# Linear attention's front: decays as rows, spread by TensorE for the first head, keys ahead of values, values' turns in step 0

## The chip, the cores and the metric

One Trainium2 chip; the program runs on eight of its cores, each on two of the 16 sequences of the batch, without talking to each other. The metric is the device time in microseconds of the slowest core.

## What is computed

Two post-norm layers, 256 wide. The first is softmax attention and a SiLU-gated feed-forward. The second is a gated delta-rule attention with 16 key heads and 32 value heads of 128, then a feed-forward with 4-bit weights. Around the edit the reference says:

```python
qkv_conv = _silu(conv(einsum('bsh,ch->bcs', hidden_states, W_qkv)))
q, k = _l2norm(q) * scale, _l2norm(k)
g = -jnp.exp(A_log) * jax.nn.softplus(a + dt_bias)      # a = hidden_states W_a
beta = jax.nn.sigmoid(b)                                 # b = hidden_states W_b
# per step t: state = state * exp(g_t); delta = (v_t - state k_t) * beta_t; state += k_t delta; o_t = state q_t
```

## The kernel before

`linear_attention` handles one key head (two value heads, two sequences: four combinations) at a time as products of 128 by 128 blocks. Every engine runs its own hand-written queue: a `front()`, then `step(n)` for n = 0 to 14, then `ending()`, joined by semaphores only. In `step(n)` head n (`now`) has its triangular matrix inverted in seven levels (`level_left`, `mask`, `level_right`, `keep_x`, `keep_t`), head n+1 (`ahead`) is projected, convolved and normed up to its matrices, head n-1 (`solving`) is solved and head n-2 (`output`) leaves. So the front prepares head 0 as `ahead` does, and step 0 has neither a head to solve nor one to put out.

The front first makes the decays of all heads (class `Decays`). TensorE projects a and b token by token (L806, weights split in two rounded parts), ScalarE and VectorE take softplus and exponentials, TensorE turns the result (L813), VectorE makes sums of decays (`vector_products`), SyncE stores these rows to DRAM (`sync_store`, L795 and L797) and loads them back spread over all partitions (L1039), once per head. VectorE's four `scan`s (L1463) turn them with GpSimd's `seeds` (L1069, beta on a diagonal) into decay matrices, GpSimd's `off_diagonal` (L1100) adds the third block.

Beside that TensorE projects K, Q, V0, V1 (`project`, L1698), ScalarE scales (L1218), VectorE adds three lags (`conv`, L1455), ScalarE takes `silu` (L1258). Squares (L1087), `sums` (L1710), `norms`, `rnorm`, `rk_cast` (L1725) and `unit_k` (L1467) norm the keys; `keys` (L1747, L1748) multiplies them with keys and queries, and VectorE's `matrices` (L1477) multiplies these with the decay matrices. `m16` (L1151) rounds the key part for the inversion, which `level_left(0)` (L1836) starts. `turn_v` and `keep_v` (L1282, L1283) lay the values out as rows. `identities` (L1571) fills the seven level matrices, `first_t` (L1547) the first inverse. Banks of PSUM: 0 for `level_left`, 1 and 2 for `level_right`, 3 for the solver, 4 to 7 for projections.

## Time and profile before

| | us |
|---|---|
| median of 3 runs | 751.59 (751.24 to 751.84) |
| the profiled execution | 751.02 |
| its span, core 4 (the slowest; others 743.8 to 748.2) | 749.0 |
| of it up to the linear attention | 114 |
| its front | 35.0 |
| step 0 | 30.4 |
| steps 1, 2 and on | 28.9, then 31.2 each |

The profile is of one execution. A timeline row gives the start and length of an instruction on its engine, and in brackets how long the engine was idle before it and which instruction released it.

### The profile page before, as it was taken

The numbers are of one execution on the slowest core, as the hardware profiler recorded it, in microseconds if no ns is written. First come the engines' busy times: TensorE is split into PE (matmuls) and PEld (weight loads), VectorE is DVE, ScalarE is ACT, GpSimd is POOL, SyncE is SP. The second block draws the span as 40 slices with busy tenths as digits, with TensorE's granted clock in tenths as the row PEclk, the third lists the DMA queues.
The fourth block names the chain that finished last, engine by engine and source line by source line (L and its number), as shares of the span: only waits on it lengthen the run. The fifth ranks groups of instructions, "written<-read, shape, count | busy, mean of one in ns | idle before, by whom it ended". The sixth has DMA issues, their size and how long they took to land. (4 is left out here: it accounts for less than half of the span.)

```text
span 749.0 us, 15801 instructions; the slowest of 8 cores (743.8 to 749.0 us)
## 1 busy us (share of the span) xinstructions
PE 661.2 (88%) x6089; PEld 563.8 (75%) x6089; DVE 536.2 (72%) x966; ACT 434.0 (58%) x988; POOL 387.3 (52%) x394
## 2 busy tenths in 40 slices
PE   6996967478989999999999999999999999759995
PEld 4763755357878888788887888878888788658885
DVE  2684354777787988879888798887988874655554
ACT  2442514255776767767677686776867765424441
POOL 2341512354376666666666667666676564344440
PEclk9998886778999999999999999999999999959998
DMA  8700000534133140421505324043140214800000
GB/s 249 253 1 1 1 0 3 87 72 85 25 76 51 51 101 5 97 50 52 100 5 96 40 62 100 7 95 57 44 100 10 63 30 86 112 1 1 1 0 29
DMA packets 23625, 43.09 MB, mean 58 GB/s; under 512 B 4864, under 2 KB 11648, under 8 KB 22784
## 3 DMA queue, kind: packets, MB, share of 16 engines
q1 hardware_dynamic: 23280, 41.83, 26.1%
q8 instruction: 49, 0.80, 0.4%
q10 hardware_dynamic: 272, 0.26, 0.1%
q14 instruction: 24, 0.20, 0.1%
HBM read 41.46 MB, written 0.62 MB: 56 GB/s over the span
## 5 line engine op out<-in xcount | busy, mean ns | idle before, releaser
L1455 DVE SCALAR_TENSOR_TENSOR conv_out<-delta_banks,taps_head,conv_out 128x510 f32<-128x510 f32 (+2 forms) x192 | 139.5, 740 | 6.2 <-ACT conv_out L1218 3.8
L1537 DVE TENSOR_TENSOR y<-delta_banks,c_level 128x512 f16<-128x512 f32 x112 | 77.7, 694 | 48.6 <-PE delta_banks L1836 48.3
L1477 DVE TENSOR_TENSOR delta_matrices<-delta_banks,decay 128x768 f32<-128x768 f32 x64 | 58.0, 948 | 12.9 <-PE delta_banks L1748 12.9
L1218 ACT ACTIVATE conv_out<-delta_banks,taps_head 128x512 f32<-128x512 f32 x64 | 43.8, 685 | 36.8 <-PE delta_banks L1698 36.7
L1117 POOL TENSOR_TENSOR y_cols_low<-XT,y_cols_high 128x1024 fp32r<-128x1024 f32 x14 | 33.1, 2366 | 54.3 <-ACT y_cols_high L1254 54.3
L1337 ACT ACTIVATE x<-delta_banks 128x512 f16<-128x512 f32 x80 | 47.3, 591 | 21.1 <-PE delta_banks L1854 21.0
L1698 PE MATMUL delta_banks<-XT_high,w_kqv_high 128*128 128x512 f32 x128 | 56.7, 443 | 1.9 <-POOL w_kqv_low L1076 1.9
L1853 PEld LDWEIGHTS delta_banks<-y,t 128*128 128x128 f16 x640 | 41.8, 99 | 16.4 <-DVE y L1537 8.2
L1342 ACT ACTIVATE t<-delta_banks 128x512 f16<-128x512 f32 x80 | 48.1, 601 | 10.1 <-PE delta_banks L1854 10.1
L1853 PE MATMUL delta_banks<-y,t 128*128 128x64 f16 x640 | 50.1, 195 | 4.1 <-DVE y L1537 4.1
L1698 PE MATMUL delta_banks<-XT_high,w_kqv_low 128*128 128x512 f32 x128 | 52.2, 408 | 0.0
L1698 PE MATMUL delta_banks<-XT_low,w_kqv_high 128*128 128x512 f32 x128 | 52.1, 407 | 0.0
L1854 PE MATMUL delta_banks<-t,y 128*128 128x64 f16 x640 | 49.6, 194 | 0.0
L1087 POOL TENSOR_TENSOR qk_squares<-conv_out 128x512 f32<-128x512 f32 x32 | 33.4, 1043 | 27.9 <-ACT conv_out L1258 27.9
L1463 DVE TENSOR_TENSOR_SCAN decay<-decays_spread,decay_seeds 128x256 f32<-128x256 f32 x64 | 45.2, 713 | 1.7 <-DMA decays_spread<-decay_scratch 1.7
L1076 POOL TENSOR_TENSOR w_kqv_low<-w_kqv_head,w_kqv_high 128x1024 fp32r<-128x1024 f32 x16 | 43.7, 2732 | 1.7 <-ACT w_kqv_high L1225 1.7
L567 POOL TENSOR_TENSOR f_gate_up_weights<-f_values,delta_matrices 128x512 f32<-128x512 fp8e4 x16 | 23.1, 1443 | 41.0 <-DVE f_down_low L549 28.5
L1258 ACT ACTIVATE conv_out<-conv_out 128x512 f32<-128x512 f32 x64 | 40.2, 630 | 3.7 <-DVE conv_out L1455 3.7
L1854 PEld LDWEIGHTS delta_banks<-t,y 128*128 128x128 f16 x640 | 42.0, 99 | 0.2
L1121 POOL TENSOR_TENSOR o_gain<-o_gain_in,c_mhalf 128x8 f32<-128x8 f32 x14 | 23.2, 1659 | 29.8 <-DVE o_gain_in L1485 29.7
L1795 PE MATMUL delta_banks<-w_out_high,y_cols_high 128*128 128x256 f32 x120 | 35.0, 291 | 2.6 <-DVE y_cols_low L1520 2.6
L1555 DVE TENSOR_TENSOR residual<-delta_banks,v_rows 128x512 fp32r<-128x512 f32 x32 | 22.0, 687 | 20.7 <-PE delta_banks L1874 20.7
(244 smaller groups left out, 2149.2 us busy)
## 6 DMA issues: line engine op xcount, KB each, us to landing
decays_spread<-decay_scratch SPq DMA_DIRECT2D x16, 768.0 KB, 9.0
w_kqv_head<-in_w_in SPq DMA_DIRECT2D x16, 512.0 KB, 10.5
w_z_head<-in_w_in SPq DMA_DIRECT2D x16, 256.0 KB, 9.0
w_out_head<-in_w_out SPq DMA_DIRECT2D x15, 256.0 KB, 9.6
up_words<-in_pg SPq DMA_DIRECT2D x1, 1024.0 KB, 9.7
up_words<-in_pu SPq DMA_DIRECT2D x1, 1024.0 KB, 12.1
up_words<-in_pd SPq DMA_DIRECT2D x1, 1024.0 KB, 14.4
delta_matrices<-in_sg SPq DMA_DIRECT2D x8, 128.0 KB, 6.4
```

The source lines that it names most:

```text
L1076: g.tensor_tensor(wL[:, :, :], w[:, :, :], wH[:, :, :], ALU.subtract).then_inc(s["kqv_low"], 1)
L1218: a.activation(cv[:, ct, :], bank[:, PB[ct], :], ACT.Copy, scale=cw[:, m % 2, ct, 3:4]).then_inc(s["conv_scaled"], 1)
L1258: a.activation(cv[:, ct, :], cv[:, ct, :], ACT.Silu).then_inc(s["silu_done"], 1)
L1337: a.activation(halves(flat(X16), lv, 0), packed(bank[:, XB[0], :], lv), ACT.Copy).then_inc(s["x_kept"], 1)
L1342: a.activation(halves(flat(T16), lv, 1), packed(bank[:, XB[1], :], lv), ACT.Copy).then_inc(s["t_kept"], 1)
L1455: v.scalar_tensor_tensor(acc[:, :, lag:256], raw[:, :, 0:256 - lag], cw[:, m % 2, ct, 3 - lag:4 - lag], acc[:, :, lag:256], ALU.mult, ALU. ...
L1463: v.tensor_tensor_scan(D[:, k, 0:256], aspread[:, k, 0:256], seed[:, k, :], 0.0, ALU.mult, ALU.add).then_inc(s["scanned"], 1)
L1477: v.tensor_tensor(MP2[:, m % 3, 2 * b:2 * b + 2, part, :], bank[:, keys_bank(m, b, part), 0:384].unsqueeze(1).to_broadcast([P, 2, 384]), D ...
L1537: v.tensor_tensor(Y16[:, lv, :, :].rearrange("p g (b two s) -> p g b two s", two=2, s=1 << lv)[:, :, :, 0, :], bank[:, YB, :].rearrange("p ...
L1698: ins = t.matmul(bank[:, PB[ct], :], a[:, kk, ct * P:ct * P + P], b[:, kk, :], start=kk == 0 and k == 0, stop=kk == 1 and k == 2)
L1853: t.matmul(packed(bank[:, XB[0], o:o + 64], lv), T16[:, g, blocks[k]], halves(Y, lv, 0), start=True, stop=True)
L1854: last = t.matmul(packed(bank[:, XB[1], o:o + 64], lv), Y, halves(T16[:, g, blocks[k]], lv, 1), start=True, stop=True)
```

## The change

Decays: a and b are now projected as rows, one 32-row column group of TensorE per token tile, from unsplit float32 weights, in two parts; bias and rate come as columns. The decay rows need no turn; beta does. For head 0 the rows are spread by 12 TensorE matmuls with a broadcast column of the identity as weights, into banks 0, 2, 3 and 7; the scans read them there, ScalarE keeps the third part of each. The DRAM store stays, for heads 1 on, and its load for head 0 goes. Head weights 0 and 1 are split in a K, Q half (`kq_high`, `kq_low`) and a V half. Of the sums, K's are taken in the front, Q's in step 0. Keys come before the queries' keys, `m16(0)` waits for two products. Into step 0 go: one matrices product, V0's and V1's `conv` and `silu`, V1's scaling, `turn_v`, `keep_v` and five `identities`.

The diff, cut to its core:

```diff
@@ -778,117 +778,105 @@
...
+    def tensor_project(self, pe, part):
+        for k, x in enumerate((self.XH, self.XL)):
+            for kk in range(2):
+                for tile in range(self.NT):
+                    last = self.nc.tensor.matmul(self.bank[tile * 32:tile * 32 + 32, part, 0:P], self.w[:, kk, part * 32:part * 32 + 32],
+                                                 x[:, kk, tile * P:tile * P + P].bitcast(F32), start=k == 0 and kk == 0, stop=k == 1 and kk == 1)
+        last.then_inc(self.s["b_projected" if part else "a_projected"], 1)
     def tensor_turn(self, pe):
...
+        pe.wait_ge(self.s["vector"], 6)
+        self.nc.tensor.transpose(self.bank[:, 1, P:2 * P], self.beta, self.c["ident"][:, :]).then_inc(self.s["b_turned"], 1)
+    def tensor_spread(self, pe, banks, done):
+        pe.wait_ge(self.s["vector"], 4)
+        for k, bank in enumerate(banks):
+            b, j = divmod(k, 2)
+            for piece, (tt, kind) in enumerate(((0, 0), (1, 0), (1, 1))):
+                r = (2 * b + tt) * 32 + j
+                last = self.nc.tensor.matmul(self.bank[:, bank, piece * P:piece * P + P], self.c["ident"][:, r:r + 1].to_broadcast([P, P]),
+                                             self.rows[:, kind, :], start=True, stop=True)
+            last.then_inc(done, 1)
...
     def scalar_decays(self, act):
...
+        act.wait_ge(self.s["vector"], 2)
+        act.wait_ge(self.s["scalar"], 1)
+        self.nc.scalar.activation(self.rows[:, 0, :], self.ln, ACT.Exp, scale=self.col[:, 2:3]).then_inc(self.s["scalar"], 1)
...
+    def scalar_keep_beta(self, act):
+        act.wait_ge(self.s["b_turned"], 1)
+        self.nc.scalar.activation(self.nbeta[:, :, :], self.bank[:, 1, P:2 * P].rearrange("p (t h) -> p t h", t=self.NT), ACT.Copy).then_inc(self.s["scalar"], 1)
...
@@ -965,6 +953,7 @@
...
+        SB = (YB, XB[1], WB, PB[V1])
...
@@ -1022,6 +1011,8 @@
...
+                    if i <= 2:
+                        sp.wait_ge(s["kq_low"], i)
...
@@ -1033,9 +1024,10 @@
...
-                if i < NH:
-                    if i:
-                        sp.wait_ge(s["off_done"], i * 2)
+                if 0 < i < NH:
+                    if i == 1:
+                        sp.wait_ge(decays.s_scratch, 16 * (NT + NT // 2))
+                    sp.wait_ge(s["off_done"], i * 2)
...
@@ -1061,7 +1053,7 @@
...
-                    pool.wait_ge(decays.s["vector"], 6)
+                    pool.wait_ge(decays.s["scalar"], 7)
...
@@ -1073,7 +1065,12 @@
...
+                cols = slice(256 if m < 2 else 0, 512)
+                g.tensor_tensor(wL[:, :, cols], w[:, :, cols], wH[:, :, cols], ALU.subtract).then_inc(s["kqv_low"], 1)
+            def kq_low(m):
+                pool.wait_ge(s["kq_high"], m + 1)
+                g.tensor_tensor(wL[:, :, 0:256], w[:, :, 0:256], wH[:, :, 0:256], ALU.subtract).then_inc(s["kq_low"], 1)
...
@@ -1143,7 +1140,7 @@
...
-                pool.wait_ge(s["mp_done"], m * 4 + 3)
+                pool.wait_ge(s["mp_done"], m * 4 + 3 if m else 2)
...
@@ -1158,12 +1155,13 @@
                 kqv_low(0)
+                square(0, 0)
                 seeds(0)
...
                 rnorm(0)
...
+                off_diagonal(0, 0)
+                kq_low(1)
+                off_diagonal(0, 1)
+                square(0, 1)
                 m16(0)
                 kqv_low(1)
...
@@ -1222,7 +1220,19 @@
...
+            def kq_high(m):
+                if m:
+                    act.wait_ge(s["kqv_loaded"], m * 16)
+                    act.wait_ge(s["proj"], m * 4 - 2)
+                a.activation(wH[:, :, 0:256], w[:, :, 0:256], ACT.Copy).then_inc(s["kq_high"], 1)
+            def keep_spread(k):
+                act.wait_ge(s["first_spread"], k + 1)
+                a.activation(aspread[:, k, 256:384], bank[:, SB[k], 256:384], ACT.Copy).then_inc(s["first_kept"], 1)
...
@@ -1256,6 +1266,21 @@
...
+            def keep_first_sums(which):
+                part = slice(64 * which, 64 * which + 64)
+                act.wait_ge(s["ss_done" if which else "k_sums"], 1)
+                a.activation(ssr[part, :], bank[part, WB if which else PB[K], 0:256], ACT.Copy).then_inc(s["ss_kept" if which else "k_sums_kept"], 1)
+            def first_norms(which):
+                act.wait_ge(s["ss_turned" if which else "k_sums_turned"], 1)
+                sums = bank[:, WB if which else PB[K], 256:384].rearrange("p (t b r) -> p t b r", t=2, b=2)[:, :, :, 0]
+                if which == 0:
+                    a.activation(norm[:, :].rearrange("p (b t) -> p t b", b=2), sums, ACT.Identity, bias=c["eps6"][:, 0:1]).then_inc(s["norm_done"], 1)
+                else:
+                    a.activation(qadd[:, 0, :, :, :], sums.unsqueeze(3).to_broadcast([P, 2, 2, 2]), ACT.Identity, scale=128e-6, bias=c["eps10"][:, 0:1]).then_inc(s["qadd_done"], 1)
...
@@ -1342,33 +1367,43 @@
             def front():
...
+                kq_high(0)
+                decays.scalar_rate(act)
+                decays.scalar_logs(act)
+                decays.scalar_decays(act)
                 kqv_high(0)
...
+                scale_out(0, K)
                 decays.scalar_beta(act)
...
+                a.preload_act_table(ACT.Silu)
                 scale_out(0, Q)
...
                 silu(0, K)
+                for k in range(2):
+                    keep_spread(k)
+                decays.scalar_keep_beta(act)
+                for k in range(2, 4):
+                    keep_spread(k)
+                keep_first_sums(0)
+                first_norms(0)
+                silu(0, Q)
                 scale_out(0, V0)
...
+                kq_high(1)
             def step(n):
...
+                if n == 0:
+                    scale_out(0, V1)
+                    kqv_high(1)
+                    keep_first_sums(1)
                 ahead(scale_out, K)
                 solving(keep_first, 0)
+                if n == 0:
+                    first_norms(1)
+                    silu(0, V0)
                 ahead(scale_out, Q)
+                if n == 0:
+                    silu(0, V1)
+                    for half in range(2):
+                        keep_v(0, half)
                 now(keep_x, 1)
                 ahead(silu, K)
                 now(keep_t, 1)
...
@@ -1457,10 +1492,13 @@
...
+                if m == 0:
+                    dve.wait_ge(s["first_kept"], k + 1)
+                elif k == 0:
+                    dve.wait_ge(s["spread"], m * 16)
...
+                v.tensor_tensor_scan(D[:, k, 0:256], aspread[:, k, 0:256] if m else bank[:, SB[k], 0:256], seed[:, k, :], 0.0, ALU.mult, ALU.add).then_inc(s["scanned"], 1)
...
@@ -1565,39 +1610,45 @@
...
             def front():
...
+                dve.wait_ge(s["kq_high"], 1)
+                v.tensor_tensor(wL[:, :, 0:256], w[:, :, 0:256], wH[:, :, 0:256], ALU.subtract).then_inc(s["kq_low"], 1)
+                decays.vector_over(dve)
+                decays.vector_soft(dve)
+                decays.vector_products(dve)
                 identities(0)
+                for lag in (1, 2, 3):
+                    conv(0, K, lag)
+                decays.vector_beta(dve)
+                for lag in (1, 2, 3):
+                    conv(0, Q, lag)
+                for k in range(3):
+                    scan(0, k)
+                unit_k(0)
+                scan(0, 3)
+                for b in range(2):
+                    first_matrices(b, 0)
                 identities(1)
...
+                first_matrices(0, 1)
             def step(n):
...
                 now(mask, 0)
                 now(first_t)
+                if n == 0:
+                    first_matrices(1, 1)
+                    for lag in (1, 2, 3):
+                        conv(0, V0, lag)
                 output(gain_input)
                 now(mask, 1)
+                if n == 0:
+                    for lag in (1, 2, 3):
+                        conv(0, V1, lag)
+                    for lv in (2, 3):
+                        identities(lv)
                 ahead(conv, K, 1)
                 ahead(conv, K, 2)
                 ahead(conv, K, 3)
...
@@ -1605,6 +1656,9 @@
...
+                if n == 0:
+                    for lv in (4, 5, 6):
+                        identities(lv)
...
@@ -1685,18 +1739,54 @@
...
+                if m == 1 and ct in (K, V0):
+                    pe.wait_ge(s["kq_low" if ct == K else "kqv_low"], 2)
+                elif ct == K:
                     pe.wait_ge(s["kqv_low"], m + 1)
-                if ct in (K, Q) and m:
-                    pe.wait_ge(s["mp_done"], m * 4)
-                elif m:
+                if ct in (K, Q):
+                    pe.wait_ge(s["mp_done"], m * 4 if m > 1 else 1 if ct == K else 3)
+                else:
                     pe.wait_ge(s["v_kept"], m * 2 - (1 if ct == V0 else 0))
                 for kk in range(2):
                     for k, (a, b) in enumerate(((wH, XH), (wH, XL), (wL, XH))):
                         ins = t.matmul(bank[:, PB[ct], :], a[:, kk, ct * P:ct * P + P], b[:, kk, :], start=kk == 0 and k == 0, stop=kk == 1 and k == 2)
                 ins.then_inc(s["proj"], 1)
+            def project_first(ct):
+                if ct == K:
+                    pe.wait_ge(s["kq_high"], 1)
+                elif ct == V0:
+                    pe.wait_ge(s["kqv_high"], 1)
+                elif ct == V1:
+                    pe.wait_ge(s["scanned"], 4)
+                for kk in range(2):
+                    for k, (a, b) in enumerate(((wH, XH), (wH, XL), (wL, XH))):
+                        if k == 2 and ct in (K, V0):
+                            pe.wait_ge(s["kq_low" if ct == K else "kqv_low"], 1)
+                        ins = t.matmul(bank[:, PB[ct], :], a[:, kk, ct * P:ct * P + P], b[:, kk, :], start=kk == 0 and k == 0, stop=kk == 1 and k == 2)
+                ins.then_inc(s["proj"], 1)
+            def first_sums(which):
+                pe.wait_ge(s["sq_done"], which + 1)
+                pe.wait_ge(s["conv_done"], K + 1)
+                if which == 0:
+                    pe.wait_ge(s["ones"], 1)
+                for b in range(2):
+                    o = 32 * (2 * which + b)
+                    last = t.matmul(bank[o:o + 32, WB if which else PB[K], 0:256], ones[:, :], sq[:, which, b * 256:b * 256 + 256], start=True, stop=True)
+                last.then_inc(s["ss_done" if which else "k_sums"], 1)
+            def turn_first_sums(which):
+                part = slice(64 * which, 64 * which + 64)
+                pe.wait_ge(s["ss_kept" if which else "k_sums_kept"], 1)
+                for tt in range(2):
...
@@ -1747,6 +1838,19 @@
...
+            def first_keys(b, part):
+                if part == 0 and b == 0:
+                    pe.wait_ge(s["k_unit"], 1)
+                    pe.wait_ge(s["scanned"], 2)
+                elif part:
+                    pe.wait_ge(s["silu_done"], Q + 1)
+                o = b * 256
+                rhs = cv[:, Q, :] if part else kn[:, :]
+                parts = bank[:, keys_bank(0, b, part), 0:384].rearrange("p (s t) -> p s t", s=3)
+                t.matmul(parts[:, 0:3:2, :], kn[:, o:o + P], rhs[:, o:o + 256].rearrange("p (s t) -> p s t", s=2), start=True, stop=True)
+                t.matmul(parts[:, 1, :], kn[:, o + P:o + 256], rhs[:, o + P:o + 256], start=True, stop=True).then_inc(s["first_keys"], 1)
...
@@ -1841,6 +1945,8 @@
...
+                    if n == 0:
+                        pe.wait_ge(s["mp_done"], 4)
...
@@ -1855,19 +1961,21 @@
             def front():
...
+                decays.tensor_project(pe, 0)
+                project_first(K)
+                decays.tensor_project(pe, 1)
+                project_first(Q)
+                decays.tensor_spread(pe, SB, s["first_spread"])
                 decays.tensor_turn(pe)
...
+                first_sums(0)
+                turn_first_sums(0)
+                project_first(V0)
                 rk_cast(0)
...
+                first_keys(0, 0)
+                first_keys(1, 0)
+                first_keys(0, 1)
+                first_keys(1, 1)
+                project_first(V1)
...
@@ -1941,11 +2049,18 @@
                 now(level_left, 0)
+                if n == 0:
+                    first_sums(1)
                 ahead(project, K)
                 now(level_left, 1)
                 solving(first, 0)
+                if n == 0:
+                    turn_first_sums(1)
                 ahead(project, Q)
                 now(level_right, 1)
+                if n == 0:
+                    for half in range(2):
+                        turn_v(0, half)
                 solving(residual, 0)
                 ahead(project, V0)
                 solving(correction, 0)
...
@@ -2074,8 +2189,8 @@
...
-                      (ab_rows[:, 0:2, :], a["rows"].to_broadcast([P, 2, 32]))]
+            later += [(ab_cols[32 * k:32 * k + 32, r:r + 1], a["rows"][0, r:r + 1, :].rearrange("r h -> h r")) for r in range(2) for k in range(4)]
...
```

## Rows read from the trace of the kernel before

**Rows 1.** Busy time by stretch, core 4: length, then each engine's busy us (instructions), clock, DMA.

```profile
114.00:149.03 35.03, 22.39 (x87) 17.40 (x88) 21.03 (x38) 13.78 (x26) 10.79 (x15) 0.67 0.27 46
149.03:179.47 30.44, 23.06 (x206) 17.75 (x206) 22.48 (x29) 14.54 (x28) 14.08 (x16) 0.72 0.41 71
240.00:300.00 60.00, 57.35 (x601) 50.35 (x601) 50.93 (x77) 43.35 (x104) 39.17 (x39) 1.00 0.25 58
```

**Rows 2.** Timeline of TensorE, front: start us, us, what [idle before <-releaser].

```profile
116.41 0.64 PE L806 MATMUL delta_banks<-w_ab_high,XT_high 128*128 128x64 f32 x2 [3.90 <-ACT w_ab_high L819]
...
121.55 0.77 PE L1698 MATMUL delta_banks<-XT_high,w_kqv_high 128*128 128x512 f32 x1
122.12 0.63 PE L1698 MATMUL delta_banks<-XT_low,w_kqv_high 128*128 128x512 f32 x1
...
125.96 0.63 PE L1698 MATMUL delta_banks<-XT_low,w_kqv_high 128*128 128x512 f32 x1
...
127.99 0.39 PE L1698 MATMUL delta_banks<-XT_low,w_kqv_high 128*128 128x512 f32 x1
...
149.03 0.41 PE L1836 MATMUL delta_banks<-ident,m 128*128 128x64 f16 x8 [3.88 <-POOL m L1151]
```

**Rows 3.** Timeline of ScalarE, front.

```profile
114.75 1.28 ACT L818 ACT_TABLE_LOAD   x1 [1.12 <-PEq L507]
...
122.99 0.40 ACT L836 ACTIVATE qk_squares<-qk_squares,c_one 128x128 f32<-128x128 f32 x1
...
145.25 1.08 ACT L1283 ACTIVATE v_rows<-delta_banks 128x512 f32<-128x512 f32 x2
```

**Rows 4.** Timeline of VectorE, front.

```profile
129.43 6.64 DVE L1455 SCALAR_TENSOR_TENSOR conv_out<-delta_banks,taps_head,conv_out 128x510 f32<-128x510 f32 x9
...
138.48 0.69 DVE L1467 TENSOR_TENSOR k_unit<-delta_banks,conv_out 128x512 f32<-128x512 f32 x1 [2.08 <-PE delta_banks L1725]
139.09 1.42 DVE L1571 COPY y<-ident 128x1024 f16<-128x1024 f16 x4
142.21 2.81 DVE L1463 TENSOR_TENSOR_SCAN decay<-decays_spread,decay_seeds 128x256 f32<-128x256 f32 x4 [1.70 <-DMA decays_spread<-decay_scratch]
144.94 3.52 DVE L1477 TENSOR_TENSOR delta_matrices<-delta_banks,decay 128x768 f32<-128x768 f32 x4
```

**Rows 5.** Timeline of GpSimd, front.

```profile
117.51 2.36 POOL L1076 TENSOR_TENSOR w_kqv_low<-w_kqv_head,w_kqv_high 128x1024 fp32r<-128x1024 f32 x1 [1.70 <-ACT w_kqv_high L1225]
...
129.84 1.23 POOL L1069 TENSOR_SCALAR_AFFINE_SELECT decay_seeds<-neg_beta_cols 128x512 f32<-128x512 f32 x2
...
147.75 1.23 POOL L1151 TENSOR_SCALAR_AFFINE_SELECT m<-delta_matrices 128x512 f16<-128x512 f32 x2 [2.03 <-DVE delta_matrices L1477]
```

**Rows 6.** Timeline of TensorE, step 0: the sums in four column groups, and the next.

```profile
163.07 0.64 PE L1710 MATMUL delta_banks<-qk_squares,ones_cols 128*32 128x256 f32 x8 [0.21 <-POOL qk_squares L1087]
163.64 0.41 PE L1836 MATMUL delta_banks<-x,m 128*128 128x64 f16 x8
```

**Rows 7.** Timeline of TensorE, front: keys' pairs.

```profile
140.67 1.06 PE L1747 MATMUL delta_banks<-conv_out,k_unit 128*128 128x256 f32 x2
...
141.95 1.06 PE L1747 MATMUL delta_banks<-k_unit 128*128 128x256 f32 x2
```

**Rows 8.** SyncE's stores of the decays, and landing of all 15 loads of L1026.

```profile
128.41 2.84 SPq L795 DMA_DIRECT2D decay_scratch<-decay_rows  x4
...
DMA to landing us min/median/max: 5.6/10.4/12.4
```

**Rows 9.** Timeline of VectorE, step 0: third mask.

```profile
161.47 0.68 DVE L1537 TENSOR_TENSOR y<-delta_banks,c_level 128x512 f16<-128x512 f32 x1
```

**Rows 10.** Timeline of VectorE: `first_t` of steps 0 and 1, core 0, then core 3.

```profile
148.58 1.53 DVE L1547 TENSOR_TENSOR t<-m,pair_columns 128x1024 f16<-128x1024 f16 x1
...
177.29 0.68 DVE L1547 TENSOR_TENSOR t<-m,pair_columns 128x1024 f16<-128x1024 f16 x1
...
148.80 1.73 DVE L1547 TENSOR_TENSOR t<-m,pair_columns 128x1024 f16<-128x1024 f16 x1
...
181.59 0.68 DVE L1547 TENSOR_TENSOR t<-m,pair_columns 128x1024 f16<-128x1024 f16 x1
```

## What it does to the time, predicted

> **What bounds the kernel now.** I read the busy time by stretch first [rows 1]. In the steady steps (240 to 300 us) TensorE is busy 57.35 of 60 us at the full clock: nothing that is edited here runs there. The edit touches the 35.03 us from the start of the linear attention (114 us) to the first recurrence of step 0 (149.03), where no engine reaches two thirds, and step 0 itself (30.44 us, TensorE 23.06, VectorE 22.48, clock 0.72). Both are chains of waits: what is saved in them, every later instruction starts earlier by, as the steps follow each other in fixed queues. So the sum is two numbers: when step 0's first `level_left` starts, and how long step 0 then takes.
>
> Then I read the front by engine, backwards. `level_left(0,0)` starts at 149.03, released by GpSimd's `m16` [rows 2]; that (1.23 us) starts at 147.75, behind the third of four `matrices` products [rows 4, 5]; these start at 144.94 behind four scans, which start at 142.21 behind the decays' way through DRAM [rows 4]. That way begins with SyncE's stores at 128.41 [rows 8]. Ahead of them lie 48 matmuls for the decays' inputs, then the K and Q projections, from 116.41 at half clock [rows 2]. The other branch, norms to `k_unit` (138.48) to the keys at half clock (their third pair starts at 141.95) [rows 4, 7], ends nearly as late. So taking away the DRAM trip alone is worth its wait, 1.70 us [rows 4], and the keys' branch must get early too; the change does both.
>
> **The front, step by step.** All times are of core 4.
> - Start. TensorE now needs nothing of the decays' weights: it starts with ScalarE's first instruction, 114.75 [rows 3], 1.66 us earlier than 116.41.
> - Decays' inputs. The 48 old matmuls (116.41 to 121.55, 5.1 us [rows 2]) go. In place are two times 16 float32 matmuls of 128 columns, four side by side in column groups. The nearest row is the sums: four of 256 float32 columns in four column groups, and TensorE is free 0.57 us after their start at full clock [rows 6]. Half the columns at half the clock is 0.57 again at most, 0.43 without fill; four sets are 1.7 to 2.3 us, I take 1.9. Were nothing side by side it would be 6.8 us (16 times 512 array cycles at 1.2 GHz, by the 0.43 us below for 512).
> - K and Q. Nine starts take 3.84 us [rows 2], 0.427 each at half clock, so 2.56 for six. 114.75 + 1.9 + 2.56 + 1.9 + 2.56 = 123.7.
> - Decays on ScalarE and VectorE: some eight small operations of 0.3 to 0.4 us [rows 3] from 116.9 end near 119.3. TensorE comes to the spread at 123.7, so 4.4 us cover them, and also the table load (1.28 us) ahead of them.
> - Spread: 12 matmuls of 128 float32 columns, each a quarter-rate 512 array cycles as the keys show (0.43 at half clock, 0.21 at full). The clock rose some 10 us after TensorE became busy at 116.41 (0.63 us per matmul at 125.96, 0.39 at 127.99 [rows 2]); with the same delay it rises near 124.8, and the spread ends at 126.8. All at half it would be 128.8.
> - Beta. Its turn stands behind the spread on TensorE's queue, then a copy (0.3), then `seeds` (0.2 + 1.23, [rows 5]): 128.9. Squares, sums, norms and `rnorm` run beside it and end near 130.2; `rk_cast` follows.
> - Scans 0 to 2: 2.81 / 4 = 0.70 each [rows 4], from 128.9 to 131.05. They now read PSUM, which no scan of the trace does; other VectorE rows read PSUM at the same price (0.69 for 512 columns, `k_unit`), so I add nothing, and 0.2 us each as the upper bound. `k_unit` 0.69: 131.7.
> - Keys. A pair is 256 + 128 float32 columns, 1.28 us at half clock from one pair's start to the next (140.67 to 141.95, [rows 7]), so 0.64 at full. The key matrices of both sequences are ready at 133.2 or 134.5, the second product (0.88 each, [rows 4]) at 134.4 or 135.5, `m16` at 135.7 or 136.8. It now waits for two products, not three.
> - But TensorE still has the queries' keys and V1's projection ahead of `level_left(0,0)`: from 131.8 four pairs and six matmuls take 3.8 us at full clock (135.6), 7.7 at half (139.5). So the start is 135.7 to 139.5. TensorE's idle gaps after 127 are 0.7, 0.3 and 1.1 us against 3.9 of work; in step 0 the clock sank in a similar mixture (mean 0.72, [rows 1]). With eight cores and the slowest counted, I take a point a little toward half: 138.0. The front is then 11.0 us shorter (9.5 to 13.3).
>
> What else was moved: VectorE's `first_matrices(0,1)` and two `identities` (0.36 each) fit before 136 and delay nothing. On GpSimd `kq_low(1)` now stands ahead of `off_diagonal(0,1)`, `square(0,1)` and `m16(0)`, and ScalarE's `kq_high(1)` waits for head 1's weights. Their load is issued behind the six stores, 3.7 us after 119.3, at 123.1, alone on the queues: 5.6 us at best, 12.4 at worst to landing [rows 8], so 128.7, against 131 when ScalarE comes to it: covered; at worst 135.5, and everything behind is some 4 us later. The half subtraction costs 1.2 of the 2.36 [rows 5]. SyncE's spread load for head 1 goes at 133.5 in place of 145.7 and is wanted in step 0's second half: covered by over 8 us. Head 0's `conv_done` now comes in step 0, and SyncE's taps of head 2 and z's weights stand behind it; they are wanted over 5 us later. The bias and rate columns are eight small DMAs far ahead in the first stage, behind which loads stand that nobody awaits for tens of microseconds: nothing.
>
> The Trainium skill ("TensorEngine Tiling (Array Packing)", Key Properties) says that a change of tiling mode drains TensorE. The trace agrees in size: the set of sums takes 0.57 where its columns alone take 0.43 [rows 6]. By the rule the four added changes of mode cost an estimated 0.6 us together, which is within what I rounded up.
>
> **Step 0.** It gets the values' work. VectorE: one product 0.88, six `conv` at 0.74 (6.64 / 9), five `identities` at 0.36 [rows 4]: 7.1 us on top of 22.48, so it becomes the bound of the first half. By its queue from the step's start to the end of `mask(0,2)`: wait 0.4, mask 0.7, `first_t` 1.2 (0.68 alone, 1.73 beside GpSimd, [rows 10]), product 0.88, three `conv` 2.2, mask 0.69, three `conv` 2.2, two `identities` 0.72, six `conv` 4.4, three `identities` 1.07, `conv` 0.74, mask 0.69 = 15.9 us. Before, it ended at 162.15, 13.1 after 149.03 [rows 9]. So 2.8 us are lost. Beside it, in that time: V1's `silu` ends 9 us in, TensorE's two turns take 1.1, ScalarE's three copies 1.7 (1.08 for two, [rows 3]), `keep_x(0,1)` behind them, and `level_left(0,2)` is due near 12.7, with V0's and V1's projections at half clock near 15: before the 15.2 at which VectorE comes to the mask. That cover is 0 to 2.5 us. After the mask the queues are the old ones, so 17.3 us as before. With the clock the whole step took 28.71 us on core 0 and 32.79 on core 3 (first `first_t` to next, [rows 10]) against 30.44 on core 4 [rows 1], so -1.8 to +2.3 beside the 2.8.
>
> The Trainium skill ("TensorE: Matmul & The Clock Gate", Part 1) says that half rate is the default and that activity releases it, at a moment that differs from run to run; the 4.1 us between these two cores agree. By the rule alone, denser work from 114.75 would bring the full clock throughout, and the sum would be 11 us instead of 8.
>
> **Sum.** 11.0 - 2.8 = 8.2 us. The profiled execution took 751.02 us (span 749.0 and 2.0 around it): 742.8. The median of the runs shown is 0.57 above it: **743.4 us**. Ends: 13.3 - 2.8 + 1.8 = 12.3 gives 739.3; 9.5 - 2.8 - 2.3 = 4.4 gives 747.2.
>
> **Rivals.**
> - Column groups don't run side by side when they accumulate (each set of four has a second and third on top). For: the sums' row has one matmul per group. Against: these wait for nothing of their own group that a queue of four doesn't hide. Twice 6.8 in place of 1.9, less 3 for the clock, which then rises inside it: some 5 us back, 748.4.
> - Head 1's load lands late and GpSimd's queue stands, as above: at 12.4 us it costs 4, 747.4. Against: no other load is under way.
> - Nothing is gained: work is only put off. The decays' trip was waited for 1.70 us only [rows 4], and values and identities come back. If the keys' branch keeps its old length behind the spread, it is 750 to 752, no change. Against: `k_unit` depends on K alone, and V0, V1 and Q stood before it.
> - Slower: step 0's values become a serial chain. Place: ScalarE's queue, where `keep_x(0,1)` stands behind `silu(0,V1)` and two `keep_v`, these behind TensorE's turns, these behind VectorE's `conv`. If VectorE's 7.1, ScalarE's 4 and TensorE's 2 us all add, step 0 is 13 us longer, and with the longer step of core 3 15.4: 751.6 - 11.0 + 15.4 = 756. It decides once step 0 grows by more than the 11.0 gained. Against: VectorE has 8 us free in step 0, and the recurrence waits only for the first of these.
>
> **Chances.** Forecast 0.79; column groups 0.05; load 0.03; nothing gained 0.05; slower 0.08. A measurement of this kernel can tell 0.2% (1.5 us) from no change. The first three are faster by more: 0.87; same 0.05; slower 0.08. The range leaves the last two out and little at either end of the forecast: 739.0 to 748.5.
>
> **What would show it.** After: first `level_left` near 138 on core 4 (134 to 139.5 supports the front; after 142 refutes it); two sets of decays' matmuls of about 1.9 us each (6.8: first rival); `m16` released by VectorE and not by a load; step 0 of 33 us with VectorE busy 29 to 30 and hardly idle before `mask(0,2)` (over 38: last rival); steps from step 1 on unchanged, so that the gain of step 1's start is that of the end. If the clock stays full from 125 to step 1's start, it is nearer 740.

## The result, and the profile after

The change made the kernel faster: 742.86 us (median) against 751.95, a ratio of 0.9877 with a 95% interval of 0.9856 to 0.9898. The profiled execution took 742.03 us. In some executions cores of one die run at a lower clock: the medians here count all executions, the ratios, profiles and spans undisturbed ones alone. The spans of its eight cores are 736.4 to 739.9 us, on the mean 738.4, where before they were 743.8 to 749.0, on the mean 746.8.

The busy time by stretch, core 4 as in [rows 1] (length, then busy us of TensorE, its weight loads, VectorE, ScalarE and GpSimd, each with its instructions, then granted clock, DMA share, GB/s). The stretches are the front (first decays' matmul to the first `level_left`), step 0, and the same 60 us of steady steps:

```profile
114.87:133.83 18.96, 17.58 (x139) 13.40 (x140) 13.62 (x23) 10.73 (x23) 10.55 (x15) 0.87 0.17 41
133.83:169.18 35.35, 22.95 (x221) 17.39 (x221) 30.48 (x41) 19.12 (x37) 13.14 (x16) 0.86 0.40 74
240.00:300.00 60.00, 57.16 (x594) 50.30 (x587) 49.41 (x75) 42.69 (x104) 38.12 (x39) 1.00 0.26 63
```

The front is no longer a chain of waits: TensorE is busy 17.58 of 18.96 us, at a clock of 0.87 where it had 0.67. Step 0 is longer, 35.35 us in place of 30.44, and VectorE is busy in 30.48 of them, where it was in 22.48. The steady steps are as before.

The timeline of TensorE in the front, core 4 (start us, us, what, idle before and its releaser), beside [rows 2, 7]:

```profile
114.87 1.08 PE L803 MATMUL delta_banks<-XT_high,w_ab_sb 128*32 128x128 f32 x16 [2.28 <-PEq L507]
115.69 1.11 PE L803 MATMUL delta_banks<-XT_low,w_ab_sb 128*32 128x128 f32 x16
116.73 0.80 PE L1769 MATMUL delta_banks<-XT_high,w_kqv_high 128*128 128x512 f32 x1
...
119.59 0.71 PE L803 MATMUL delta_banks<-XT_high,w_ab_sb 128*32 128x128 f32 x16
120.13 0.61 PE L803 MATMUL delta_banks<-XT_low,w_ab_sb 128*32 128x128 f32 x16
120.67 0.50 PE L1769 MATMUL delta_banks<-XT_high,w_kqv_high 128*128 128x512 f32 x1
...
122.17 2.84 PE L819 MATMUL delta_banks<-decay_rows,c_ident 128*128 128x128 f32 x24
124.84 0.27 PE L810 MATMUL delta_banks<-c_ident,decay 128*128 128x128 f32 x1
...
129.58 0.70 PE L1852 MATMUL delta_banks<-k_unit 128*128 128x256 f32 x2 [0.90 <-DVE k_unit L1505]
...
130.33 0.60 PE L1852 MATMUL delta_banks<-k_unit 128*128 128x256 f32 x2
...
133.83 0.41 PE L1940 MATMUL delta_banks<-ident,m 128*128 128x64 f16 x8
```

A set of decays' matmuls takes 1.86 us at half clock (114.87 to 116.73) and 1.08 at full; the clock rises inside the second set, where a group of 16 records falls from 1.11 to 0.71 and 0.61 us. (The profile writes two records for each of these float32 matmuls.) A pair of keys' products takes 0.75 and 0.66 us from start to start, all at full clock, against 1.28 at half before.

VectorE in the front and in step 0, core 4, beside [rows 4, 9, 10]:

```profile
127.09 1.85 DVE L1501 TENSOR_TENSOR_SCAN decay<-delta_banks,decay_seeds 128x256 f32<-128x256 f32 x3 [1.11 <-POOL decay_seeds L1061]
128.86 0.67 DVE L1505 TENSOR_TENSOR k_unit<-delta_banks,conv_out 128x512 f32<-128x512 f32 x1
129.44 0.68 DVE L1501 TENSOR_TENSOR_SCAN decay<-delta_banks,decay_seeds 128x256 f32<-128x256 f32 x1
130.53 1.82 DVE L1522 TENSOR_TENSOR delta_matrices<-delta_banks,decay 128x768 f32<-128x768 f32 x2 [0.42 <-PE delta_banks L1853]
...
134.92 0.67 DVE L1592 TENSOR_TENSOR t<-m,pair_columns 128x1024 f16<-128x1024 f16 x1
...
146.52 2.43 DVE L1614 COPY y<-ident 128x1024 f16<-128x1024 f16 x3
148.87 0.73 DVE L1490 SCALAR_TENSOR_TENSOR conv_out<-delta_banks,taps_head,conv_out 128x510 f32<-128x510 f32 x1
149.52 0.68 DVE L1582 TENSOR_TENSOR y<-delta_banks,c_level 128x512 f16<-128x512 f32 x1
...
154.24 2.84 DVE L1501 TENSOR_TENSOR_SCAN decay<-decays_spread,decay_seeds 128x256 f32<-128x256 f32 x1
```

and GpSimd there, core 4, beside [rows 5]:

```profile
129.40 1.26 POOL L1073 TENSOR_TENSOR w_kqv_low<-w_kqv_head,w_kqv_high 128x512 fp32r<-128x512 f32 x1 [0.35 <-ACT w_kqv_high L1230]
...
132.51 1.27 POOL L1148 TENSOR_SCALAR_AFFINE_SELECT m<-delta_matrices 128x512 f16<-128x512 f32 x2 [0.27 <-DVE delta_matrices L1522]
...
147.07 1.59 POOL L1138 TENSOR_SCALAR_AFFINE_SELECT delta_matrices<-delta_matrices 128x512 f32<-128x512 f32 x2
...
154.18 2.35 POOL L1069 TENSOR_TENSOR w_kqv_low<-w_kqv_head,w_kqv_high 128x1024 fp32r<-128x1024 f32 x1
```

The scans wait for GpSimd's seeds now (1.11 us) and not for a DMA. `m16` is released by VectorE. In step 0 two things stand out that the sum did not have: three identities take 2.43 us, which alone are 0.36 each, and one scan takes 2.84 us, which alone is 0.68. Each has a GpSimd instruction beside it.

**Over all eight cores** (means of the profiled executions): the front, with the 1.66 us of waiting for weights ahead of it before, went from 34.7 to 18.9 us, step 0 from 30.6 to 35.5. That makes step 1 start 10.9 us earlier after the stage's own start; in absolute time it is 9.8, since the stage began 1.1 us later on the mean. Steps 1 to 14 took 433.9 and 434.8 us, and from the last head's first `level_left` to the end it was 134.7 and 135.1. So 9.8 - 1.0 - 0.4 is the 8.4 by which the mean span fell; the slowest core gained 9.1. The growth of step 0 lies mostly ahead of the end of `mask(0,2)`: 12.4 us before and 16.6 now up to there, 18.2 and 19.0 behind it.

### The profile page after: what moved, and what is told of

Its sections match the earlier page's. It is cut to its first block and busy times, and to the rows that moved or that the text cites. A ratio compares the mean times of both kernels' runs of the same rounds, so it can differ in the third digit from the quotient of the medians.

```text
span 739.9 us, 15953 instructions; the slowest of 8 cores (736.4 to 739.9 us)
## 1 busy us (share of the span) xinstructions
PE 657.2 (89%) x6155; PEld 559.7 (76%) x6155; DVE 537.3 (73%) x964; ACT 436.2 (59%) x994; POOL 386.6 (52%) x395
## 5 line engine op out<-in xcount | busy, mean ns | idle before, releaser
L1515 DVE TENSOR_TENSOR delta_matrices<-delta_banks,decay 128x768 f32<-128x768 f32 x60 | 54.5, 948 | 13.3 <-PE delta_banks L1839 13.3
L1959 PEld LDWEIGHTS delta_banks<-y,t 128*128 128x128 f16 x640 | 41.5, 98 | 20.2 <-DVE y L1582 12.4
L1754 PE MATMUL delta_banks<-XT_high,w_kqv_high 128*128 128x512 f32 x120 | 52.0, 434 | 0.8 <-ACT v_rows L1308 0.8
L1084 POOL TENSOR_TENSOR qk_squares<-conv_out 128x512 f32<-128x512 f32 x32 | 33.5, 1047 | 31.9 <-ACT conv_out L1268 31.9
L1754 PE MATMUL delta_banks<-XT_high,w_kqv_low 128*128 128x512 f32 x120 | 48.0, 400 | 0.0
L1754 PE MATMUL delta_banks<-XT_low,w_kqv_high 128*128 128x512 f32 x120 | 47.9, 399 | 0.0
L1069 POOL TENSOR_TENSOR w_kqv_low<-w_kqv_head,w_kqv_high 128x1024 fp32r<-128x1024 f32 (+1 forms) x16 | 41.7, 2608 | 5.0 <-ACT w_kqv_high L1224 5.0
L1501 DVE TENSOR_TENSOR_SCAN decay<-decays_spread,decay_seeds 128x256 f32<-128x256 f32 x60 | 43.5, 728 | 0.0
L1899 PE MATMUL delta_banks<-w_out_high,y_cols_high 128*128 128x256 f32 x120 | 35.6, 297 | 2.6 <-DVE y_cols_low L1565 2.6
```

What stands on the lines that cost most here:

```text
L1069: g.tensor_tensor(wL[:, :, cols], w[:, :, cols], wH[:, :, cols], ALU.subtract).then_inc(s["kqv_low"], 1)
L1501: v.tensor_tensor_scan(D[:, k, 0:256], aspread[:, k, 0:256] if m else bank[:, SB[k], 0:256], seed[:, k, :], 0.0, ALU.mult, ALU.add).then_i ...
L1515: v.tensor_tensor(MP2[:, m % 3, 2 * b:2 * b + 2, part, :], bank[:, keys_bank(m, b, part), 0:384].unsqueeze(1).to_broadcast([P, 2, 384]), D ...
L1754: ins = t.matmul(bank[:, PB[ct], :], a[:, kk, ct * P:ct * P + P], b[:, kk, :], start=kk == 0 and k == 0, stop=kk == 1 and k == 2)
L1959: t.matmul(packed(bank[:, XB[0], o:o + 64], lv), T16[:, g, blocks[k]], halves(Y, lv, 0), start=True, stop=True)
```

## The experiments

All start from the changed kernel. The last three columns are the front, step 0 (both on the mean of the profiled execution's cores) and the span on the mean of cores and of all compared executions. The kernels were timed in several series, each with the kernel before beside them, whose median in the later series is 752.6 to 753.0; so two variants are better compared by their ratios than by their medians.

| kernel | median us | ratio to before, 95% | front | step 0 | span |
|---|---|---|---|---|---|
| before | 751.95 | 1 | 34.7 | 30.6 | 747.1 |
| after | 742.86 | 0.9877 (0.9856 to 0.9898) | 18.9 | 35.5 | 738.6 |
| e1 decays through DRAM | 750.79 | 0.9984 (0.9956 to 1.0013) | 25.7 | 35.8 | 745.2 |
| e2 48 narrow matmuls ahead | 754.44 | 1.0034 (1.0007 to 1.006) | 10.4 + 18.5 | 35.6 | 749.8 |
| e3 values' taps in the front | 742.9 | 0.9868 (0.985 to 0.9885) | 18.8 | 34.9 | 736.4 |
| e4 GpSimd's subtraction later | 741.01 | 0.9838 (0.9817 to 0.9859) | 18.7 | 32.2 | 734.6 |
| e5 identities beside their masks | 744.9 | 0.9904 (0.9884 to 0.9925) | 19.0 | 35.8 | 738.6 |
| e6 e4 and e5 | 743.64 | 0.9874 (0.9846 to 0.9902) | 18.9 | 34.4 | 736.9 |
| e7 filler on TensorE | 743.56 | 0.9887 (0.9863 to 0.991) | 18.7 | 36.3 | 739.8 |
| e8 e6 and filler | 742.05 | 0.9864 (0.9845 to 0.9883) | 18.8 | 32.2 | 735.9 |
| e9 e4, identities early | 740.49 | 0.983 (0.9816 to 0.9844) | 18.7 | 32.1 | 734.5 |
| e10 e9 and filler | 739.48 | 0.9832 (0.981 to 0.9854) | 18.6 | 32.0 | 734.4 |

**e1: what was the way through DRAM worth?** Everything stays but the spread.

```diff
-                decays.tensor_spread(pe, SB, s["first_spread"])
-                if 0 < i < NH:
+                if i < NH:
-                v.tensor_tensor_scan(D[:, k, 0:256], aspread[:, k, 0:256] if m else bank[:, SB[k], 0:256], ...
+                v.tensor_tensor_scan(D[:, k, 0:256], aspread[:, k, 0:256], ...
```

> The changed kernel with head 0's decays loaded back from DRAM as before; TensorE's spread and ScalarE's copies of it are gone, all else is as changed. Theory: the keys' branch now ends so early that the trip is waited for in full. The stores start at 119.4 and are issued by 122.1, the load takes some 9 us, so the first scan starts near 132.5 instead of 127.0, and head 1's weights land later behind the same load: level_left(0,0) is 5 to 6 us later, the kernel at 748 to 749. Rival: the trip was worth only the 1.7 us that VectorE waited for it before; then 743 to 745.

Nearly the whole gain is gone: 750.79 us, more than the 748 to 749 expected; the rival, 743 to 745, is refuted. The timeline of VectorE in e1, core 6:

```profile
131.77 1.86 DVE L1495 TENSOR_TENSOR_SCAN decay<-decays_spread,decay_seeds 128x256 f32<-128x256 f32 x3 [6.70 <-DMA decays_spread<-decay_scratch]
133.54 0.67 DVE L1499 TENSOR_TENSOR k_unit<-delta_banks,conv_out 128x512 f32<-128x512 f32 x1
134.12 1.70 DVE L1495 TENSOR_TENSOR_SCAN decay<-decays_spread,decay_seeds 128x256 f32<-128x256 f32 x1
```

and of GpSimd on the same core:

```profile
134.01 1.27 POOL L1074 TENSOR_TENSOR w_kqv_low<-w_kqv_head,w_kqv_high 128x512 fp32r<-128x512 f32 x1
```

In the kernel before the scans waited 1.70 us for that load; with all else early they wait 6.70. A wait's size says what it costs beside the other branch as that is now: once the keys' branch is short, the whole trip is bare. The front is 6.8 us longer, and the clock in it is 0.72 to 0.78: TensorE stood idle for 5.59 us ahead of the keys, and three of their four pairs then ran at half clock. On core 6 the front is 7.1 us longer than in the changed kernel, 5.2 of them ahead of the first scan and 1.9 behind it. By the ratio the rest of the change without the spread gives 1.2 us, which the interval (0.9956 to 1.0013) does not tell from nothing, and the spread on top of it gives 8.0. The spread alone, on the kernel before, was not tried; the wait of 1.70 us there [rows 4] argues for little.

The fourth scan shows a second thing. Here it reads the decays from SBUF and takes 1.70 us beside GpSimd's subtraction; in the changed kernel it reads them from PSUM, stands beside the same subtraction (129.44 and 129.40 above) and takes 0.68.

**e2: what did narrow matmuls cost?** 48 matmuls of 64 columns, read by nobody, ahead of the first set.

```diff
+                for _ in range(4):
+                    for tile in range(4):
+                        for kk in range(2):
+                            t.matmul(bank[:, PB[V0], tile * 64:tile * 64 + 64], XH[:, kk, tile * P:tile * P + P], XL[:, kk, 0:64], start=True, stop=True)
+                ...
                 decays.tensor_project(pe, 0)
```

> The changed kernel with 48 matmuls of 64 columns (the old shape of the decays' inputs) ahead of the new ones, their result read by nobody. Theory A: such narrow matmuls, mostly weight loads, don't release the clock; it rises some 5 us after the first dense work, near 124.6, and step 0 starts the full 5.1 us later: 747.5 to 748.5. Theory B: any busy TensorE releases it, or chance of time; it rises near 119.5 as in the changed kernel, the narrow ones and what follows run faster, and only 2 to 3 us are lost: 745 to 746.

The busy time by stretch of e2, core 0: the narrow ones, and the front behind them:

```profile
115.78:126.13 10.35, 10.35 (x48) 10.29 (x48) 0.69 (x1) 2.10 (x3) 0.94 (x3) 0.50 0.01 2
126.13:144.54 18.41, 17.03 (x141) 13.12 (x140) 12.93 (x22) 8.66 (x20) 9.63 (x12) 0.90 0.19 56
```

and the timeline of TensorE there:

```profile
126.13 1.08 PE L803 MATMUL delta_banks<-XT_high,w_ab_sb 128*32 128x128 f32 x16
...
129.44 0.53 PE L1769 MATMUL delta_banks<-XT_high,w_kqv_high 128*128 128x512 f32 x1
129.81 0.39 PE L1769 MATMUL delta_banks<-XT_low,w_kqv_high 128*128 128x512 f32 x1
```

TensorE was busy without a gap for 10.35 us and stayed at the lower level (0.50, 1.2 GHz) on all eight cores. It rose 3.4 to 4.8 us, by core, after the column groups and K began; in the changed kernel, without the narrow ones ahead, that was 3.8 to 5.2 us after their start. The front behind is as long as without them, so they only add: 11.2 us on the mean span, 11.6 on the median. Both theories missed the time, and A has the mechanism right: the cost is twice what it said, since the old matmuls that the 48 were to copy were only 24, at 0.21 us each for the 5.1 us [rows 2].

**e3: does it matter in which order VectorE does the values' taps?** The six `conv` of V0 and V1 run ahead of step 0 instead of between its first masks.

```diff
                 first_matrices(0, 1)
+                for ct in (V0, V1):
+                    for lag in (1, 2, 3):
+                        conv(0, ct, lag)
```

> The changed kernel with the six conv of V0 and V1 back in VectorE's front, ahead of mask(0,0). Theory: VectorE's queue bounds the stretch up to mask(0,2), so the order of its work is worth nothing but the idle 0.7 us ahead of mask(0,0): 742.0 to 743.0. Rival: what was gained by the change is that the values' work lies behind the start of the inversion; then 4.4 us come back: 747.

Nothing at the slowest core, 742.9 us, as expected; what leaves one place of VectorE's queue comes back in another. One thing besides the order changed: on all eight cores the three identities now miss GpSimd's instruction (1.09 us for the three in place of 2.43), and step 0 is 0.6 us shorter. The mean span is 2.2 us lower.

**e4: the scan beside the subtraction.** GpSimd's `kqv_low` of head 2 moves behind `off_diagonal`, in step 0 alone.

```diff
-                later(kqv_low)
+                if n:
+                    later(kqv_low)
                 output(wo_low)
                 ahead(off_diagonal, 0)
                 output(y_low)
                 ahead(off_diagonal, 1)
+                if n == 0:
+                    later(kqv_low)
```

> The changed kernel with GpSimd's subtraction for head 2's weights moved in step 0 from behind rnorm to behind off_diagonal. In the changed kernel scan(1,0) starts in the same moment and takes 2.83 us instead of 0.69. Theory: the two hinder each other; apart, the scan takes 0.7, mask(0,4) comes 2 us earlier and the kernel is 1.5 to 2.1 us faster: near 741. Rival: the second half of step 0 is set by TensorE at half clock: within 0.3 us of 742.9.

The timeline of VectorE in e4, core 6:

```profile
147.48 2.43 DVE L1617 COPY y<-ident 128x1024 f16<-128x1024 f16 x3
...
155.20 0.68 DVE L1504 TENSOR_TENSOR_SCAN decay<-decays_spread,decay_seeds 128x256 f32<-128x256 f32 x1
```

and of GpSimd:

```profile
159.54 2.35 POOL L1069 TENSOR_TENSOR w_kqv_low<-w_kqv_head,w_kqv_high 128x1024 fp32r<-128x1024 f32 x1
```

The scan takes 0.68 us on all eight cores, step 0 is 3.4 us shorter on their mean (2.55 on core 6), the mean span 4.0. The median is 1.85 us lower, the ratio by 2.9 us, with intervals that just overlap. The cause of the 2.84 us is shown: the same scan, with the same operands, costs 0.68 when the subtraction is elsewhere.

**e5, e6: the identities.** They too had a GpSimd instruction beside them, so e5 spreads them over the queue, each ahead of its mask, and e6 is e4 and e5 together.

```diff
                 ahead(conv, V1, 3)
+                if n == 0:
+                    identities(4)
                 ahead(scan, 0)
...
+                if n == 0:
+                    identities(5)
                 now(mask, 5)
+                if n == 0:
+                    identities(6)
                 ahead(matrices, 0)
```

> The changed kernel with five of the seven identities moved: 1 and 2 into VectorE's idle 1.07 us ahead of the first scan, 3 stays, 4 ahead of scan(1,0), 5 ahead of mask(0,5), 6 behind it. In the changed kernel three of them beside GpSimd's minus_i take 2.44 us instead of 1.1. Theory: VectorE's queue up to mask(0,2) gets 3.2 us shorter, but level_left(0,2) ends only 0.8 us ahead of that mask, as the projections ahead of it run at half clock: 0.8 to 1 us faster, near 742. Rival: VectorE alone is the bound: 3 us faster, near 740.

> The changed kernel with the moves of the identities and of GpSimd's subtraction together. Theory: they lie in different halves of step 0 and add up: 2.3 to 3 us faster, 740 to 740.6. Rival: the second half has a floor in TensorE's keys at half clock, and only one of them counts: near 741.5.

Both missed: 744.9 and 743.64 us, neither shown faster than the changed kernel at the slowest core. The timeline of VectorE in e5, core 5:

```profile
155.17 2.57 DVE L1616 COPY y<-ident 128x1024 f16<-128x1024 f16 x1
157.66 0.68 DVE L1501 TENSOR_TENSOR_SCAN decay<-decays_spread,decay_seeds 128x256 f32<-128x256 f32 x1
```

and in e6, core 2:

```profile
150.34 0.69 DVE L1587 TENSOR_TENSOR y<-delta_banks,c_level 128x512 f16<-128x512 f32 x1 [1.54 <-PE delta_banks L1948]
...
160.06 2.41 DVE L1619 COPY y<-ident 128x1024 f16<-128x1024 f16 x1
```

In e5 the copy stands where the scan stood and takes the collision: 2.57 us for one, beside the same subtraction. In e6 the moved subtraction (159.84 on that core) meets another identity, on all eight cores. But with the queue ahead of `mask(0,2)` emptied, VectorE waits there 1.53 us for ScalarE's V1 and 1.54 for `level_left`, whose V0 and V1 run at half clock, and step 0 is 35.5 us on this core and four others. On core 0 the two waits are 1.18 and 0.19 us, the second sequence's keys run at full clock and not at half, and step 0 is 32.5 us, as on cores 1 and 6, with the same collision. So moving work off one collision onto another is worth nothing in e5, while what makes the five cores of e6 long is TensorE's clock; e8 bears this out below.

**e7, e8: is the half clock in step 0 worth anything?** 30 matmuls of 128 fp16 columns, read by nobody, go into TensorE's idle time ahead of `turn_v`, alone (e7) and on top of e6 (e8).

```diff
+                if n == 0:
+                    pe.wait_ge(s["qadd_done"], 1)
+                    for _ in range(30):
+                        t.matmul(bank[:, WB, 384:512], c["ident16"][:, :], c["ident16"][:, :], start=True, stop=True)
                 if n == 0:
                     for half in range(2):
                         turn_v(0, half)
```

> The changed kernel with 30 matmuls of 128 float16 columns, read by nobody, in TensorE's idle stretch of step 0 ahead of the values' turns. Theory: they keep the full clock, so V0's and V1's projections end 1.3 us or more earlier, but mask(0,2) waits for VectorE: no change, within 0.5 us of 742.9. Rival: TensorE's clock is what makes step 0 longer: 1.5 us or more faster.

> The two moves and the filler together. Theory: with VectorE's queue shortened TensorE's clock becomes what level_left(0,2) waits for, and the filler that did nothing alone now gives up to 1.3 us: 738.8 to 739.6. Rival: the filler is worth nothing here either: 740 to 740.6.

The busy time from 142 to 150 us of e6, core 2:

```profile
142.00:150.00 8.00, 6.79 (x26) 5.05 (x27) 5.13 (x8) 5.26 (x11) 3.26 (x4) 0.58 0.16 36
```

and of e8, core 6:

```profile
142.00:150.00 8.00, 5.53 (x57) 4.30 (x54) 7.02 (x11) 6.70 (x12) 2.89 (x4) 1.00 0.14 34
```

The filler lifts the clock there from 0.58 to 1.00. Alone it gains nothing (743.56, step 0 even 0.7 us longer): `mask(0,2)` ends at the same moment of the step, as VectorE's queue sets it. Where that queue has been emptied, it takes step 0 from 34.4 to 32.2, 31.8 on six of the eight cores, though the identity beside the subtraction takes 2.42 us there too. The mean span is 1.0 us lower; the ratios (0.9874 and 0.9864) overlap, so for the slowest core a gain is not shown. The time, 742.05, missed both the theory and the rival.

**e9, e10: a version without the collisions.** e4, and all identities in one place, ahead of the key taps, where GpSimd does nothing; e10 with the filler too.

```diff
-                    for lv in (2, 3):
+                    for lv in (2, 3, 4, 5, 6):
                         identities(lv)
...
-                if n == 0:
-                    for lv in (4, 5, 6):
-                        identities(lv)
```

> The changed kernel with the head's low-parts subtraction of GpSimd behind its off-diagonal subtractions, as in e4_gpsimd_later, and identities 4 to 6 copied right behind identities 2 and 3, ahead of the key and query taps, where GpSimd subtracts nothing. Theory (VectorE's queue sets step 0 and loses time where a copy or a scan starts beside a GpSimd subtraction): the three copies take 1.1 us instead of 2.44, the scan keeps its 0.68 us, and step 0 falls from the 32.2 us of e4 to 30.9 to 31.5; time 739.8 to 740.5 us. Rival (TensorE at half clock and its turns of the values set mask(0,2), as the idle time ahead of it in e6_both_moved suggests): VectorE only waits longer ahead of mask(0,2), step 0 stays at 32 us or is 35 us on some cores, time 741 us or more.

> The same with the 30 filler matmuls of 128 columns, whose output nobody reads, in TensorE's idle time of step 0, as in e7_filler and e8_both_and_filler. Theory: with VectorE's queue shortened, the half clock of the values' projection is what shows next; the filler lifts the clock for it, and step 0 comes to 30.5 to 31.5 us on every core, none at 33 or 35; time 739 to 740.2 us. Rival (VectorE's queue still sets step 0): no more than 0.3 us from e9_identities_early.

The timeline of VectorE in e9, core 0:

```profile
137.29 1.76 DVE L1617 COPY y<-ident 128x1024 f16<-128x1024 f16 x5
...
145.92 0.69 DVE L1585 TENSOR_TENSOR y<-delta_banks,c_level 128x512 f16<-128x512 f32 x1 [1.50 <-PE delta_banks L1940]
```

TensorE's keys on the same core:

```profile
154.03 0.68 PE L1838 MATMUL delta_banks<-k_unit 128*128 128x256 f32 x2
```

and those of e10, core 6:

```profile
154.85 1.20 PE L1838 MATMUL delta_banks<-k_unit 128*128 128x256 f32 x2
```

The five identities take 1.76 us, all at their own price. But step 0 stays at 32.1 us, and the mean span at 734.5: the time shows again as the wait of 1.50 us for `level_left`. The mean spans of e4, e9 and e10 are equal within 0.2, and their ratios overlap, so the lower medians of e9 and e10 are not clear of noise. Both times (740.49 and 739.48) lie in what their theories said, but by luck: step 0 is at 32.1 and 32.0 us, where the theories wanted at most 31.5, so e9's rival has the mechanism, and the filler's theory fell as well. The rows say why: on the four cores of e9 where V0 and V1 ran at half clock throughout (0 and 5 to 7), the keys ran at full (0.68), and step 0 took 31.8; on the other four the clock rose within V0 and V1, the keys ran at half (1.20), and it took 32.4. In e10 V0 and V1 run at full on all eight, the keys at half on all eight, and it takes 31.9 to 32.4. The filler moves the stretch at half clock; it does not take it away.

e9 beats both kernels: its interval lies wholly below that of the change.

## Why the prediction was right, and where it was not

Predicted 743.4 us, measured 742.9. The direction and the size hold, but that the number is so close is partly luck: two misses pointed in opposite ways (the front 4.2 us shorter than forecast, step 0 2.1 us longer), and the 1.4 us that step 1 and on lose on the mean were in no term. By its steps, on core 4:

| | predicted | after |
|---|---|---|
| start of TensorE | 114.75 | 114.87 |
| a decays' set at half clock | 1.9 us | 1.86 us |
| clock at full from | 124.8 | within 119.59 to 120.13 |
| spread: start, end | 123.7, 126.8 | 122.17, 124.84 |
| head 1's weights issued | 123.1 | 122.24 |
| seeds' end, first scan | 128.9 | 126.98, 127.09 |
| `k_unit` done | 131.7 | 129.5 |
| keys, per pair | 0.64 or 1.28 us | 0.66 us |
| `level_left(0,0)` | 138.0 (135.7 to 139.5) | 133.83 |
| step 0 longer by | 2.8 us | 4.9 us |
| start of step 1 earlier by | 8.2 us | 10.3 us |

- **The front's mechanism held**: the order of its steps, what waits for what, the price of a decays' set, seeds ahead of the scans, two products ahead of `m16`, and a start of TensorE that no longer waits for weights. `level_left(0,0)` lies outside its range, 4.2 us early.
- **The clock's term was mis-sized.** I took "some 10 us after TensorE became busy" from [rows 2], where the first 5.1 us were narrow matmuls. It came 4.9 us after the start. e2 shows that the delay was not to be carried over: with narrow matmuls ahead the level stayed the lower one for all their 10.35 us, and it rose 3.4 to 4.8 us after the column groups began. The old trace holds the same number, if one counts from its first matmul of 512 columns (121.55 [rows 2]): 4.1 to 5.4 us, by core. The early clock is 1.5 us at the spread's start and 2.2 at `k_unit`'s end; the other 2.0 us lie between `k_unit` and `level_left`, where I took a point in the middle and all of it ran at full. The Trainium skill ("TensorE: Matmul & The Clock Gate", Part 1) says that half rate is the default and activity releases it; the 11 us that I gave for it were a full clock throughout, which the first 4.9 us at half refute.
- **Scans from PSUM** cost 0.62 each, nothing more than from SBUF: the 0.2 us of the upper bound did not come. I missed that they would be cheaper beside GpSimd (0.68 against 1.70 in e1).
- **Step 0's term was mis-sized by 2.1 us.** VectorE was busy 30.48 us, near the 29 to 30 forecast, and its queue to the end of `mask(0,2)` took 16.4 us against 15.9; but "after the mask the queues are the old ones, so 17.3 us as before" was false: 19.0. The queues are the old ones and meet at other moments. Before, on this core, the first scan kept its 0.68 us and the second took 1.70 beside the subtraction; now the first takes 2.84 and the second 0.67, 1.1 us more together. This is not new to the change: on cores 1, 3, 5 and 6 the kernel before had the whole collision already, as the timelines of VectorE and GpSimd of core 3 show:

```profile
164.58 2.83 DVE L1463 TENSOR_TENSOR_SCAN decay<-decays_spread,decay_seeds 128x256 f32<-128x256 f32 x1
164.52 2.35 POOL L1076 TENSOR_TENSOR w_kqv_low<-w_kqv_head,w_kqv_high 128x1024 fp32r<-128x1024 f32 x1
```

So on the mean of cores the part behind the mask grew by 0.8 us only, and the part ahead of it by 4.1, as it had ended after 12.4 us on the mean and not after core 4's 13.1. The -1.8 to +2.3 us that the prediction gave to the clock hold this collision too: cores 0 and 3 differ in granted clock (0.84 and 0.74 in step 0) and in the scan (2.17 and 2.83). Ahead of the mask, 1.36 of the identities' 2.43 us are of the same kind, partly made up by `first_t` at 0.67 in place of 1.2. e4 shows the scan's part; that of the identities is worth little (e9), as `level_left(0,2)` is late there anyway.
- **The load of head 1's weights** was covered: ScalarE's `kq_high(1)` followed at once behind its predecessor, and GpSimd's `kq_low(1)` (129.40) waited for ScalarE alone.
- **Rivals.** Column groups one after another (6.8 us a set): refuted by 1.86. Late load: refuted. Nothing gained: refuted, though e1 shows what was true of it: without the spread the rest moves the time by 1.2 us only, which is not clear of no change. Slower by a serial chain of the values: refuted, VectorE is hardly idle ahead of `mask(0,2)`, and step 0 grew by 4.9 us, not 11.
- "Steps from step 1 on unchanged" holds within a small loss: each of them is 0.06 us longer (28.93 to 28.99 for step 1, 1.0 us over all), in the changed kernel, and 0.7 to 1.0 us over all in every variant. Why was not tried and stays open.
- **The 48 old matmuls** were 24; their 5.1 us were read from the rows, so the sum did not suffer.

Of the 4.0 us that e4 gains on the mean core, 1.85 (by the medians) to 2.9 (by the ratios) reach the slowest. From the last head's first `level_left` to the end it takes 132.4 to 138.0 us, by core and execution, and the maximum of eight cores picks the unlucky ones. What decides that length was not tried.

## What to carry to other kernels

A wait measured at the meeting of two branches bounds what one branch is worth alone, not what both are worth together: cost them as a pair, and test by undoing one. When work moves onto an engine, look at what the other of VectorE and GpSimd runs at the same moments; here a copy or a scan out of SBUF that started just behind a GpSimd subtraction of 2.35 us lasted a little longer than that (2.40 to 2.85), and the scan that read one operand from PSUM kept its 0.68 beside one of 1.26. Look at all cores before calling such a meeting new: the profile of one core shows only one way in which the queues meet. The moment at which the clock rises was not to be carried over from a stretch with other instructions ahead of it, and the filler moved the slow stretch as easily as it removed it.

## What the runs showed of the hardware beyond that

- VectorE and GpSimd stop each other: beside one subtraction of 2.35 us a scan takes 2.84 in place of 0.68 and an fp16 copy 2.57 in place of 0.40, while the scan with an operand in PSUM kept 0.68 beside one of 1.26. The Trainium skill ("SBUF — State Buffer", Who interferes with whom) says that a VectorE instruction with two SBUF inputs contends with a GpSimd instruction that reads SBUF, that copies in a 2-port mode contend too, and that the later one blocks until the first is done. The traces agree, in the direction too: in the front a copy and `first_t` came first, and GpSimd's half subtractions took 1.45 and 1.55 us (119.46 and 135.19 on core 4) where the one at 129.40 took 1.26.
- Accumulating float32 matmuls in four column groups run side by side: 16 of 128 columns in 1.86 us at half clock, 1.08 at full.
- 48 matmuls of 64 columns back to back kept TensorE busy for 10.35 us at a granted clock of 0.50, on each of the eight cores.
